# A selective-scan decoder: GpSimd makes delta·u·B for four of sixteen states, with their decays in PSUM

**Profiler page.** How to read it: one execution, slowest core, us unless ns; L and a number is a source line. 1 busy time by engine, 2 the same in 40 slices (tenths; PEclk the granted TensorE clock), 3 DMA queues, 4 the chain that set the end, 5 groups by cost and what they waited for, 6 DMA issues and landing times.

```text
span 1115.0 us, 8435 instructions
## 1 busy us (share of the span) xinstructions
PE 952.3 (85%) x2648; PEld 399.9 (36%) x2648; DVE 748.9 (67%) x922; ACT 596.0 (53%) x954; POOL 395.7 (35%) x175
## 2 busy tenths in 40 slices
PE   6697778998999869788897979788798878899997
PEld 2233223444443323233332324233333334644443
DVE  0899965435221179999989999998998884442222
ACT  3775432003444557667575767757675653434444
POOL 1455533000000036575656556575656560000000
PEclk9699879999999989999999999999999898989999
DMA  6001000400000000100001000100000020000000
GB/s 221 0 1 37 0 1 0 170 3 7 0 1 1 0 0 1 37 10 0 10 0 47 1 0 10 37 11 0 10 1 1 0 111 42 1 1 0 1 1 19
DMA packets 5565, 22.11 MB, mean 20 GB/s; under 512 B 1136, under 2 KB 1264, under 8 KB 4656
## 3 DMA queue, kind: packets, MB, share of 16 engines
q1 hardware_dynamic: 5520, 21.57, 5.5%
HBM read 21.05 MB, written 0.52 MB: 19 GB/s over the span
## 4 chain that ended last, share of the span: by engine, by line
PE 50%; DVE 24%; issue 13%; ACT 12%; POOL 0%; DMA 0%; SPq 0%; DVEq 0%; ACTq 0%
DVE arena L1064 11%; PE bank L605 9%; PE bank L629 9%; DVE bank L1057 7%; PE bank L381 6%; PE bank L425 6%; PE bank L570 3%; PE bank L565 2%; ACT ffw L815 2%; PE bank L692 2%; PE bank L408 1%; ACT ffw L809 1%; ACT L742 1%; PE bank L387 1%; DVE arena L1072 1%
## 5 line engine op out<-in xcount | busy, mean ns | idle before, releaser
L1064 DVE TENSOR_TENSOR_SCAN arena<-ffw,bank 128x512 f32<-128x512 f32 x320 | 372.0, 1204 | 1.1 <-ACT ffw L809 0.5
L1343 POOL TENSOR_TENSOR arena<-arena,ffw 128x1024 f32<-128x1024 f32 x80 | 188.4, 2355 | 160.0 <-DVE arena L1064 131.1
L1343 POOL TENSOR_TENSOR KE_mid<-arena,ffw 128x1024 f32<-128x1024 f32 x80 | 188.5, 2356 | 141.5 <-DVE arena L1064 135.7
L1057 DVE TENSOR_TENSOR bank<-arena,bank 128x512 f32<-128x512 f32 x320 | 204.3, 685 | 21.3 <-PE bank L408 20.8
L815 ACT ACTIVATE ffw<-bank 128x512 f32<-128x512 f32 x160 | 94.9, 593 | 221.3 <-PE bank L412 220.9
L809 ACT ACTIVATE ffw<-arena,negA 128x504 f32<-128x504 f32 x320 | 208.1, 706 | 0.3
L425 PE MATMUL bank<-KE_mid,const 128*128 128x512 f32 x320 | 158.8, 622 | 4.2 <-POOL KE_mid L1343 4.2
L425 PE MATMUL bank<-arena,const 128*128 128x512 f32 x320 | 156.3, 620 | 0.0
L408 PE MATMUL bank<-parts,bc_sel 96*128 96x512 bf16 x160 | 64.1, 401 | 91.9 <-DVE bank L1057 91.6
L629 PE MATMUL bank<-arena,ffw 128*128 128x512 f32 x256 | 132.1, 598 | 3.7 <-ACT arena L942 3.6
L605 PE MATMUL bank<-X,ffw 128*128 128x512 f32 x256 | 133.1, 603 | 0.0
(11 more groups left out here) (153 smaller groups left out, 946.9 us busy)
## 6 DMA issues: line engine op xcount, KB each, us to landing
ffw<-in_w SPq DMA_DIRECT2D x4, 2048.0 KB, 11.2
wconv<-in_conv_w SPq DMA_DIRECT2D x5, 512.0 KB, 4.4
late<-in_late SPq DMA_DIRECT2D x10, 256.0 KB, 2.6
early<-in_early SPq DMA_DIRECT2D x5, 499.0 KB, 3.5
pio<-in_pin SPq DMA_DIRECT2D x1, 1024.0 KB, 12.5
pio<-in_pout SPq DMA_DIRECT2D x1, 1024.0 KB, 14.7
bc_sel<-in_bc_sel SPq DMA_DIRECT2D x1, 768.0 KB, 10.1
X<-in_x SPq DMA_DIRECT2D x1, 512.0 KB, 3.9
```

The source lines that it names most:

```text
L1057: V.tensor_tensor(DBU[:, c], DU[h][:, c], BB, ALU.mult).then_inc(dbu_ready, 1)
L1064: V.tensor_tensor_scan(H[n % H_RING][:, c], DA[:, n % DA_RING, c], DBU[:, c], 0.0, ALU.mult, ALU.add).then_inc(scan_done, 1)
L1343: G_.tensor_tensor(G[n % G_RING], H[n % H_RING], CS[n % CS_RING].unsqueeze(1).broadcast_to([P, CH, HALF]), ALU.mult).then_inc(g_ready, 1)
```

**Timings so far.**

| What | Value |
|---|---|
| time, median of 3 runs | 1114.14 us (1111.23 to 1114.23) |
| the profiled execution, its own time | 1116.76 us |
| its span | 1115.0 us |
| TensorE (PE) busy | 952.3 us, 85% |
| VectorE (DVE) busy | 748.9 us, 67% |
| ScalarE (ACT) busy | 596.0 us, 53% |
| GpSimd (POOL) busy | 395.7 us, 35% |
| VectorE scans | 372.0 us, 320 of 1204 ns |
| VectorE products with B | 204.3 us, 320 of 685 ns |
| mean granted TensorE clock | 0.958 |

**Computes.**

```python
def _mamba_block(x, p):
    xn = _rmsnorm(x, p['norm_w'])
    xp, z = jnp.split(xn @ p['Win'], 2, axis=-1)
    xc = jax.nn.silu(_causal_depthwise_conv(xp, p['conv_w'], p['conv_b']))
    dt, Bm, Cm = jnp.split(xc @ p['Wx'], [DT_RANK, DT_RANK + D_STATE], axis=-1)
    delta = jax.nn.softplus(dt @ p['Wdt'] + p['bdt'])
    A = -jnp.exp(p['A_log'])
    ...
    def step(h, inp):                       # for each of the 16 states
        dA = jnp.exp(d_t[:, :, None] * A)
        h = dA * h + (d_t * u_t)[:, :, None] * b_t[:, None, :]
        y = jnp.einsum('bdn,bn->bd', h, c_t)
    ...
    return x + ((ys + u * Dp) * jax.nn.silu(z)) @ p['Wblk']
```

**Modification.** Four states, 1, 3, 13 and 15, change engine. TensorE spreads their B rows into the bank that carries the C rows, ScalarE copies them to a tile in SBUF, and GpSimd multiplies them by delta·u into a ring of two buffers in SBUF. Their decays are written by ScalarE into DBU, chunk by chunk, each once the previous state's scan of that chunk has ended, with the first token of each of the eight sequences set to zero by a small second write. The scan then reads its decays from PSUM and its input from SBUF. The decay ring shrinks from six to four buffers; the three decays of the next slot that end a slot move ahead of the row copies there. The projection of delta (xproj) is issued ahead of the state sums of its step, the B and C rows are copied ahead of the delta rows, and three state sums are issued one step later.

```diff
-DA_RING, H_RING, G_RING, CS_RING, EXP_AHEAD = 6, 4, 8, 4, 3
+DA_RING, H_RING, G_RING, CS_RING, EXP_AHEAD = 4, 4, 8, 4, 3
+POOL_B = (1, 3, 13, 15)
+VEC_B = [n for n in range(NST) if n not in POOL_B]
+NPB, NVB, DBS_RING = len(POOL_B), len(VEC_B), 2
+B_ROW_AT = {1: -2, 3: 0, 13: 10, 15: 12}
+DBS_AT = {1: -1, 3: 1, 13: 11, 15: 13}
+def rows_at(n):
+    return [("c", n + 1)] * (0 <= n + 1 < NST) + [("b", m) for m in POOL_B if B_ROW_AT[m] == n]
-YSUM_AT = {..., 8: (4,), 9: (5,), 10: (6,), 11: (7,), ...}
+YSUM_AT = {..., 8: (), 9: (4,), 10: (5, 6), 11: (7,), ...}
-            "dt_copy", "bc_hi", "bc_mid", ...]
+            "bc_hi", "dt_copy", "bc_mid", ...]
...
 # TensorE
+            def spread_row(s, kind, n, h):
+                wait(pe, cs_ready, ROW(s, kind, n))
+                k = NST + n if kind == "c" else n
+                mm(CC, bc_sel[:, k * P:(k + 1) * P], parts[h][:], start=True, stop=True).then_inc(c_ready, 1)
...
+                        if n == PE_AT["xproj"]:          # now ahead of this step's ysum
+                            xproj(s + 1, o)
...
 # ScalarE
+            def decay_psum(s, n, h):
+                for c in range(CH):
+                    act.wait_ge(scan_done, 2 * T(s, n) - 1 + c)
+                    o = DBU[:, c].rearrange("p (q t) -> p q t", q=SEQS)
+                    d = DL[h][:, c].rearrange("p (q t) -> p q t", q=SEQS)[:, :, 1:SEQ]
+                    A(o[:, :, 1:SEQ], d, ACT.Exp, scale=negA[h][:, c * NST + n:c * NST + n + 1])
+                    A(o[:, :, 0], zeros[:], ACT.Identity).then_inc(dap_ready, 1)
+            def copy_row(s, kind, n):
+                act.wait_ge(c_ready, ROW(s, kind, n) + 1)
+                if kind == "c":
+                    wait(act, g_ready, T(s, n) - CS_RING + 1)
+                    A(CS[n % CS_RING], CC, ACT.Identity).then_inc(cs_ready, 1)
+                else:
+                    wait(act, dbs_ready, PB_(s, n))
+                    A(BS[:], CC, ACT.Identity).then_inc(cs_ready, 1)
...
                 for n in range(NST):
-                    if n + 1 < NST:
-                        copy_c(s, n + 1)
-                    elif nxt is not None:
-                        copy_c(s + 1, 0)
+                    if n in POOL_B:
+                        decay_psum(s, n, h)
+                    if n + 1 == NST and nxt is not None:
+                        for k in range(EXP_AHEAD):
+                            decay(s + 1, k, o)
+                    for kind, m in rows_at(n):
+                        copy_row(s, kind, m)
+                    if nxt is not None:
+                        for kind, m in rows_at(n - NST):
+                            copy_row(s + 1, kind, m)
...
-                    if n + EXP_AHEAD < NST:
-                        decay(s, n + EXP_AHEAD, h)
-                    if n + 1 == NST and nxt is not None:
-                        for m in range(EXP_AHEAD):
-                            decay(s + 1, m, o)
+                    if n in VEC_B and VEC_B.index(n) + EXP_AHEAD < NVB:
+                        decay(s, VEC_B.index(n) + EXP_AHEAD, h)
...
 # VectorE
             def scan_n(s, n):
-                vec.wait_ge(da_ready, T(s, n) + 1)
                 wait(vec, g_ready, T(s, n) - H_RING + 1)
...
+                if n in POOL_B:
+                    j = PB_(s, n)
+                    vec.wait_ge(dbs_ready, j + 1)
+                    for c in range(CH):
+                        vec.wait_ge(dap_ready, 2 * j + 1 + c)
+                        V.tensor_tensor_scan(H[n % H_RING][:, c], DBU[:, c], DBS[j % DBS_RING][:, c], 0.0,
+                                             ALU.mult, ALU.add).then_inc(scan_done, 1)
...
-                    mul_b(s, n, h)
+                    if n in VEC_B:
+                        mul_b(s, n, h)
...
 # GpSimd
+            def mul_b(s, n):
+                j = PB_(s, n)
+                pool.wait_ge(cs_ready, ROW(s, "b", n) + 1)
+                pool.wait_ge(vec_prep, vec_step(s, "du1"))
+                if j >= DBS_RING:
+                    sj, k = divmod(j - DBS_RING, NPB)
+                    pool.wait_ge(scan_done, 2 * T(sj, POOL_B[k]) + 2)
+                G_.tensor_tensor(DBS[j % DBS_RING], DU[s % 2], BS[:].unsqueeze(1).broadcast_to([P, CH, HALF]), ALU.mult).then_inc(dbs_ready, 1)
+            def scan(s, lead=False, last=False, conv_layer=None, kv=False):
+                for n in range(-1 if lead else 0, NST):
+                    for m in POOL_B:
+                        if DBS_AT[m] == n:
+                            mul_b(s, m)
+                        if DBS_AT[m] == n - NST and not last:
+                            mul_b(s + 1, m)
+                    if n < 0:
+                        continue
                     mul_c(s, n)
```

More of the change, by code:

```diff
@@ L47 @@
 BCROWS = 2 * NST
-DA_RING, H_RING, G_RING, CS_RING, EXP_AHEAD = 6, 4, 8, 4, 3
+DA_RING, H_RING, G_RING, CS_RING, EXP_AHEAD = 4, 4, 8, 4, 3
 YSUM_LAG = 2
+POOL_B = (1, 3, 13, 15)
[5 more added lines that the diff above has]
+    return [("c", n + 1)] * (0 <= n + 1 < NST) + [("b", m) for m in POOL_B if B_ROW_AT[m] == n]
+ROWS = [r for n in range(-2, NST - 1) for r in rows_at(n)]
 ARENA = 19968
@@ L79 @@
 VEC_AT = {"gated": 2, "resid": 4, "xn": 6, "bc_res": 11, "bc_lo": 12, "du": 14}
-YSUM_AT = {2: (), 3: (0,), 4: (1,), 5: (2, 3), 6: (), 7: (), 8: (4,), 9: (5,), 10: (6,), 11: (7,), 12: (8,), 13: (9, 10), 14: (11, 12)}
+YSUM_AT = {2: (), 3: (0,), 4: (1,), 5: (2, 3), 6: (), 7: (), 8: (), 9: (4,), 10: (5, 6), 11: (7,), 12: (8,), 13: (9, 10), 14: (11, 12)}
 CHUNKS = NE * FC
@@ L121 @@
 ACT_PREP = ["square", "ln_var", "rstd", "exp_a", "neg_a", "conv0", "u1", "u0", "z0", "z1",
-            "dt_copy", "bc_hi", "bc_mid", "delta0", "delta1", "du_in0", "du_in1"]
+            "bc_hi", "dt_copy", "bc_mid", "delta0", "delta1", "du_in0", "du_in1"]
 VEC_PREP = ["xn", "bc_res", "bc_lo", "du0", "du1"]
@@ L256, in decoder @@
         bank = ctx.enter_context(nc.psum_tensor("bank", [P, 8, HALF], F32))
+        BS = sb("BS", [P, HALF])
+        DBS = [ffw_flat[:, (DA_RING * CH + CS_RING + k * CH) * HALF:(DA_RING * CH + CS_RING + (k + 1) * CH) * HALF].rearrange("p (c t) -> p c t", c=CH)
+               for k in range(DBS_RING)]
+        zeros = sb("zeros", [P, SEQS])
         Y = bank[:, 0:2]
@@ L270, in decoder @@
         b_ready, c_ready, cs_ready, da_ready = sem("b_ready"), sem("c_ready"), sem("cs_ready"), sem("da_ready")
+        dbs_ready, dap_ready = sem("dbs_ready"), sem("dap_ready")
         dbu_ready, scan_done, g_ready, ysum_done = sem("dbu_ready"), sem("scan_done"), sem("g_ready"), sem("ysum_done")
@@ L285, in T, with VB_, PB_, ROW @@
             return s * NST + n
+        def VB_(s, n):
+            return s * NVB + VEC_B.index(n)
+        def PB_(s, n):
+            return s * NPB + POOL_B.index(n)
+        def ROW(s, kind, n):
+            return s * len(ROWS) + ROWS.index((kind, n))
         def wait(eng, s, v):
@@ L403, in spread_b @@
             def spread_b(s, n, h):
-                wait(pe, dbu_ready, 2 * T(s, n))
+                wait(pe, dbu_ready, 2 * VB_(s, n))
                 if n == 0:
@@ L408, in spread_b, with spread @@
                 mm(BB, bc_sel[:, n * P:(n + 1) * P], parts[h][:], start=True, stop=True).then_inc(b_ready, 1)
-            def spread_c(s, n, h):
-                wait(pe, cs_ready, T(s, n))
-                mm(CC, bc_sel[:, (NST + n) * P:(NST + n + 1) * P], parts[h][:], start=True, stop=True).then_inc(c_ready, 1)
+            def spread_row(s, kind, n, h):
+                wait(pe, cs_ready, ROW(s, kind, n))
+                k = NST + n if kind == "c" else n
+                mm(CC, bc_sel[:, k * P:(k + 1) * P], parts[h][:], start=True, stop=True).then_inc(c_ready, 1)
+            def spread(s, n, h, nxt):
+                if n < 0:
+                    spread_b(s, 0, h)
+                elif n in VEC_B and n != VEC_B[-1]:
+                    spread_b(s, VEC_B[VEC_B.index(n) + 1], h)
+                elif n == NST - 1 and nxt is not None:
+                    spread_b(s + 1, 0, 1 - h)
+                for kind, m in rows_at(n):
+                    spread_row(s, kind, m, h)
+                if nxt is not None:
+                    for kind, m in rows_at(n - NST):
+                        spread_row(s + 1, kind, m, 1 - h)
             def skip(s, h, layer):
@@ L465, in scan @@
                 if lead:
-                    spread_b(s, 0, h)
-                    spread_c(s, 0, h)
+                    for kind, m in rows_at(-2):
+                        spread_row(s, kind, m, h)
+                    spread(s, -1, h, None)
                 for n in range(NST):
-                    if n + 1 < NST:
-                        spread_b(s, n + 1, h)
-                        spread_c(s, n + 1, h)
-                    elif nxt is not None:
-                        spread_b(s + 1, 0, o)
-                        spread_c(s + 1, 0, o)
+                    spread(s, n, h, nxt)
                     if fin and n < YSUM_LAG:
@@ L514, in scan @@
```

(62 more changed lines are left out.)

**After the run.** Run time went up by 2.6%.

The changed kernel takes 1145.25 us (median of 4 runs, 1142.01 to 1150.3), the kernel before 1114.18 us beside it. The ratio is 1.0263, with a 95% interval of 1.0231 to 1.0295: slower by 2.6%. The profiled execution took 1142.37 us, its span is 1140.6 us, 25.6 us more than the 1115.0 of before.

The account below looks back on a forecast made before the run. The prediction took VectorE, busy 56.86 of 60 us, to set the end of the ten slots. It summed 1114 - 47 + 29 + 10 = 1106 and took 1105 us, range 1085 to 1121.

Parts of the forecast that it names:

- what is saved: VectorE drops two multiplications in four of sixteen states: 1.18 us a pair, 4.7 us per slot, 47 us in ten.
- within its idle time: ScalarE's four more row copies (about 0.5 us each) and eight zero writes (about 0.2 us) fit its idle time.
- about stay: VectorE's existing waits of 1.15 and 1.04 us about stay; the earlier projection buys them back in small part.
- eight turns into the next slot: At slot ends ScalarE reaches decay 1 after 9.4 us, VectorE wants it at 5.8: 3.6 us each, 29 us.
- scans of states 3, 13 and 15: Waits for their decays in the one PSUM buffer: about 1 us a slot, 10 us.
- the way to the slow side that it named: Either of two ScalarE or TensorE delays adds 1.5 us per slot, ending at 1120 us; slower was given 0.24.
- one half: ScalarE's decay and zero write together take longer than one scan of 1.2 us.
- The other half: TensorE's ping-pong with ScalarE's row copies stalls the next product too.

**Why the prediction was wrong.**

**The main cause.** The kernel took 1145.3 us where 1105 was forecast, because the B rows of the four states travel through the single PSUM bank of the C rows. TensorE may write the next row only after ScalarE has copied the last, and both engines work in order, so each of these rows holds up the work behind it, on TensorE and on ScalarE. With the row products left out and the copies kept the kernel took 1113.5 us; with the copies left out too, 1104.8 us, 1% under the kernel before. The profile agrees: VectorE's waits in the ten slots grew by 72 us with the change, and by 22 without the rows. So the rows cost 40 us of the whole time, 32 of them with the products and their hand-over. In the ten slots alone it is 49 us, 30 with the products and 19 with the copies: in the kernel without rows the other stages ran 11 us longer at a lower granted clock.

**Right: what is saved.** VectorE does without 40 pairs of 1.18 us, 47 us; its busy time fell from 748.9 to 704.6 us. (The pair named as an example, 628.36 to 629.56, gives 1.20; others in the slot give 1.18.)

**Wrong, the step that failed: the four B rows were put at nothing outside the turn from one slot to the next.** The forecast said that ScalarE's four more copies of 0.5 us lie "within its idle time" and that the waits of today "about stay"; TensorE's products were counted only between the copies at the turn. Here are the terms of the forecast for VectorE's new waits over the ten slots, and what was measured with the rows and with the rows left out:

| New waits of VectorE, us | forecast | changed kernel | rows left out |
|---|---|---|---|
| eight turns into the next slot (scan of state 1, product of state 0) | 29 | 27.8 | 19.3 |
| scans of states 3, 13 and 15 | 10 | 26.1 | 10.7 |
| scan of state 1 at the two starts where no slot runs before | 0 | 11.7 | 6.5 |
| before the B and C residual and before delta·u | 0 | 12.0 | -0.3 |
| all other waits, mostly of products with B for TensorE | 0 | -5.6 | -14.6 |
| sum | 39 | 71.9 | 21.6 |

Without the rows the second and the fourth term come out as forecast, the second in its sum only: scans 13 and 15 then do not wait at all in the ordinary slot, and nearly all of the 10.7 us is scan 13 in the second and the last slot and scan 3 at the two starts. With the rows the two terms are 28 us above the forecast. The B rows of states 13 and 15 stand just ahead of the next slot's preparation, and there the waits grew: 1.15 to 1.75 us before the residual, 1.04 to 1.93 us before delta·u. The new order by itself is not to blame: with all sixteen products back on VectorE it took 1113.6 us, and the wait before the residual fell from 1.15 to 0.68 us. A busy share of 40 of 60 us says nothing about whether the idle time lies where a copy stands.

**Right in size, in part by luck: the turn into the next slot.** The forecast had 3.6 us at each turn, from six exponentials, three row copies and two more exponentials ahead of the decay of state 1. It measured 3.11 us at five of the eight turns and 1.61 plus 2.53 us at three. At these three the rows come late: TensorE was held at the bank, so the B row of state 0 is late (1.61), and ScalarE stands for the next row before it comes to decay 1 (2.53). Without the rows 2.41 us are left at each turn, so 8 of the 28 us are the rows', where the forecast had counted the copies at the turn in. With two of the three early pairs of exponentials, and the one that follows the copies, moved behind that decay the kernel took 1139.9 us, 5 us less and hardly clear of the spread, and the wait fell to 1.32 us while 0.86 came back before the scan of state 3: the exponentials are a part, not the whole.

**Put at nothing: the starts and the slot beside the gates.** At the two starts where nothing runs ahead, the scan of state 1 waited 6.41 and 5.27 us, of which 3.82 and 2.68 stay without the rows. In the second slot, where ScalarE also copies the gates, the scan of state 13 waited 5.38 us, and 5.99 without the rows: that one belongs to the late PSUM decay and the gates.

**The sum.** The forecast had 39 us of new waits against 47 saved; it was 72. Of the way to the slow side that it named, one half is not what happened: a decay and its zero write took 0.7 us, less than one scan. The other half, the exchange of rows between TensorE and ScalarE stalling the next product too, is what happened, but it was given 15 us above the forecast, where the time came out 40 above.

**Were the decays in PSUM a mistake?** The 61 us of waits before the four states' scans end with ScalarE's last write there (53 by the profile; for the other 8 it names GpSimd, but the scan starts 0.13 us after that write there too). But with all decays in SBUF the kernel took 1177.1 us: those waits were gone, and the four states' scans took 2408 ns each instead of 1208. What stays open is how the 30 us of the products divide between TensorE's stand, ScalarE's idle time for the product, and the product itself.

**What to carry to other kernels.**

Work taken off the fullest engine has to be brought to another one, and the bringing (here a row product, a copy, a shared bank) is priced by what stands behind it in program order on each engine that takes part, not by its duration or by busy shares. Before adding to a hand-over through a single buffer, look for the stretches in which its producer has no gap and those in which its consumer is late. Here neither place was free: at the end of the slot ScalarE was late, and with two of the rows moved to the middle, where TensorE has no gap, the slot was as long as before. Separate "new order" from "new work" in one run each: here the order was harmless and the rows were the loss. And compare kernels stage by stage: stages that no edit touched moved by up to 11 us, at another granted clock, and the kernel with two rows in the middle looked slower for that, though its slots were not.

**What the runs showed of the hardware.**

A VectorE scan of 128x512 f32 with one input in PSUM took 1204 ns (1186 to 1221) beside a GpSimd that was busy 37.57 of 60 us. With both inputs in SBUF it took 1190 to 3387 ns, 2408 in the mean: 28 of 80 took up to 1216 ns, 42 took 3297 or more. GpSimd's own products suffered with it; its timeline in the kernel with all decays in SBUF:

```profile
614.91 3.28 POOL L1421 TENSOR_TENSOR ffw<-arena,BS 128x1024 f32<-128x1024 f32 x1
618.14 2.34 POOL L1411 TENSOR_TENSOR KE_mid<-arena,ffw 128x1024 f32<-128x1024 f32 x1
```

The product at 614.91 overlaps the last 1.1 us of the pair of scans that began at 611.61 and takes 3.28 us, 0.9 us longer than usual, as if it stood for most of that time; the one at 618.14 runs beside work with an input in PSUM and takes 2.34. The Trainium skill, "GPSIMD Engine Reference", section "Key points", says that GpSimd shares its SBUF interfaces with VectorE and that they contend when a VectorE instruction has two SBUF inputs. The trace agrees, and adds the size for this pair: up to 2.8 times for the scan, 1.4 times for the product.

Where ScalarE writes made no such difference: an exponential of 128x504 took 676 ns into PSUM and 706 ns into SBUF, and the zero write of 128x8 into PSUM 165 ns.
